# Openings of five phases in a two-layer transformer kernel: order of the first products, and the banks of the first transposes

## What was changed

Each `Norm` is given a list of banks for its transposes: (0, 1, 4, 5, 0, 1, 0, 1) in the feed-forward phases, (0, 1, 2, 3, 0, 1, 0, 1) in `wide`, and a tile waits for the split of the last tile that used its bank. In `ffn_a` and `ffn_c` the `ar` products wait for the split of their own two parts alone; the transposes of the base and up weights follow the `ar` product of tiles 0, 1 and 2, and on DVE the second half's `xn` stand between the splits of the weights; the bias's load comes last. In `ffn_a` the moments of tiles 6 and 7 stand behind the first four `xn`. In `wide` the block of the opening is gone: its work stands ahead of the steps in one block, the first projection follows four transposed tiles, the other four stand between projections, and DVE splits the first `wq` and `wk`, POOL only `wv`.

```diff
--- before.py
+++ after.py
@@ -130,11 +130,16 @@
     moments_rstd_pool(pool, m, 0, 0)
 
 
+def same_bank_ahead(banks, n):
+
+    return max([m for m in range(n) if banks[m % len(banks)] == banks[n % len(banks)]], default=None)
+
+
 class Norm:
 
 
-    def __init__(self, core, name, ctx, begun=True):
-        self.core, self.begun = core, begun
+    def __init__(self, core, name, ctx, begun=True, banks=(0, 1, 0, 1, 0, 1, 0, 1)):
+        self.core, self.begun, self.banks = core, begun, banks
         self.moments = Moments(core, f"{name}_norm")
         self.xn = core.sbuf(f"{name}_xn", [P, NT, D], ctx=ctx)
         sem = lambda n: core.sem(f"{name}_norm_s_{n}")
@@ -142,17 +147,22 @@
         self.s_xn, self.s_t, self.s_hi, self.s_lo = sem("xn"), sem("t"), sem("hi"), sem("lo")
 
     def bank(self, t):
-        return self.core.bank(t % 2)
+        return self.core.bank(self.banks[t])
 
 
 def norm_begin_dve(dve, n, x_ready=None):
 
-    if not n.begun:
-        for t in range(NT):
+    def moments(tiles):
+        for t in tiles:
             if t % X_TILES == 0:
                 dve.wait_ge(x_ready[t // X_TILES], 16)
             moments_tile_dve(dve, n.moments, t)
+
+    if not n.begun:
+        moments(range(0, NT - X_TILES))
     norm_apply_dve(dve, n, FIRST_HALF)
+    if not n.begun:
+        moments(range(NT - X_TILES, NT))
 
 
 def norm_rstd_pool(pool, n):
@@ -180,8 +190,9 @@
 def norm_transpose_pe(pe, n, tiles=range(NT)):
     for t in tiles:
         pe.wait_ge(n.s_xn, t + 1)
-        if t >= 2:
-            pe.wait_ge(n.s_lo, t - 1)
+        ahead = same_bank_ahead(n.banks, t)
+        if ahead is not None:
+            pe.wait_ge(n.s_lo, ahead + 1)
         for k in range(KT):
             ins = pe.transpose(n.bank(t)[:, k * P:(k + 1) * P], n.xn[:, t, k * P:(k + 1) * P], n.core.ident[:])
         ins.then_inc(n.s_t, 1)
@@ -234,8 +245,9 @@
         blocks, width, hi, lo, load = w.parts[n]
         if load is not None:
             pe.wait_ge(w.s_load[load], 16)
-        if n >= len(w.banks):
-            pe.wait_ge(w.s_lo, n - len(w.banks) + 1)
+        ahead = same_bank_ahead(w.banks, n)
+        if ahead is not None:
+            pe.wait_ge(w.s_lo, ahead + 1)
         for k, block in enumerate(blocks):
             rows = block.shape[0]
             ins = pe.transpose(w.bank(n)[:, k * width:k * width + rows], block, w.core.ident[0:rows, 0:rows])
@@ -273,7 +285,8 @@
     with ExitStack() as ctx:
         sb = lambda n, shape, dtype=F32: core.sbuf(f"{name}_{n}", shape, dtype, ctx)
         sem = lambda n: core.sem(f"{name}_s_{n}")
-        norm, ahead = Norm(core, name, ctx, begun=x_in is None), Moments(core, f"{name}_next")
+        norm = Norm(core, name, ctx, begun=x_in is None, banks=(0, 1, 4, 5, 0, 1, 0, 1))
+        ahead = Moments(core, f"{name}_next")
         base_nat = sb("base_nat", [P, KT, D])
         a_nat = sb("a_nat", [P, 1, D])
         r_nat = sb("r_nat", [EXPERTS, D])
@@ -294,22 +307,23 @@
         combine = sb("combine", [P, TB, EXPERTS])
         scaled = sb("scaled", [P, NT, ER])
         st_hi, st_lo = sb("st_hi", [P, 2, P], F32R), sb("st_lo", [P, 2, P], F32R)
-        BIAS, FIRST_B = 3, 4
-        LAST_B = FIRST_B + KT - 1
+        LAST_B, BIAS = 2 + KT, 3 + KT
+        DOWN_PARTS, BASE_PARTS, UP_PART = (0, 1), range(2, 2 + KT), 2 + KT
+        PARTS_BEHIND = {0: (2, 3), 1: (4, 5), 2: (6,), 3: ()}
         w = Weights(core, name,
                     [(a_nat[:, 0, :], a_stack.rearrange("e r c -> (e r) c")),
                      (r_nat[:], w_router),
-                     (base_nat[:], w_base.rearrange("(r p) c -> p r c", p=P)),
-                     (bias[:], b_base.rearrange("(a c) -> a c", a=1).broadcast_to([P, D]))]
+                     (base_nat[:], w_base.rearrange("(r p) c -> p r c", p=P))]
                     + [(b_nat[:, o, :].rearrange("p (e r) -> p e r", e=EXPERTS),
-                        b_stack[:, o * P:(o + 1) * P, :].rearrange("e p r -> p e r")) for o in range(KT)],
+                        b_stack[:, o * P:(o + 1) * P, :].rearrange("e p r -> p e r")) for o in range(KT)]
+                    + [(bias[:], b_base.rearrange("(a c) -> a c", a=1).broadcast_to([P, D]))],
                     [row_tile(a_nat, ar_hi[:, :, 0:ER], ar_lo[:, :, 0:ER], 0, 0),
                      ([r_nat[:, k * P:(k + 1) * P] for k in range(KT)], EXPERTS,
                       ar_hi[:, :, ER:], ar_lo[:, :, ER:], 1)]
                     + [row_tile(base_nat, base_hi, base_lo, r, 2) for r in range(KT)]
                     + [([b_nat[:, o, :] for o in range(KT)], P,
                         up_hi[:].rearrange("p a (k c) -> p (a k) c", c=P),
-                        up_lo[:].rearrange("p a (k c) -> p (a k) c", c=P), LAST_B)], banks=(2, 3, 6, 7))
+                        up_lo[:].rearrange("p a (k c) -> p (a k) c", c=P), LAST_B)], banks=(2, 3, 6, 7, 6, 7, 6))
         s_x = [sem(f"x{n}") for n in range(NT // X_TILES)]
         s_const, s_bias, s_xb, s_chain = sem("const"), sem("bias"), sem("xb"), sem("chain")
         s_ar, s_down, s_gap, s_odds = sem("ar"), sem("down"), sem("gap"), sem("odds")
@@ -353,11 +367,13 @@
             @block.scalar
             def _(act):
                 norm_hi_act(act, norm, FIRST_HALF)
-                weights_hi_act(act, w, w.range())
+                weights_hi_act(act, w, DOWN_PARTS)
                 for half in range(B):
                     for t in range(half * TB, half * TB + TB):
                         act.wait_ge(s_ar, t + 1)
                         act.activation(down[:, t, :], core.bank(2 + t % 2, ER + EXPERTS), ACT.Copy).then_inc(s_down, 1)
+                        if half == 0:
+                            weights_hi_act(act, w, PARTS_BEHIND[t])
                     act.wait_ge(s_gap, half + 1)
                     act.activation(odds[:], gap[:], ACT.Exp).then_inc(s_odds, 1)
                     if half == 0:
@@ -395,8 +411,12 @@
 
                 norm_begin_dve(dve, norm, s_x if x_in is not None else None)
                 norm_lo_dve(dve, norm, FIRST_HALF)
-                weights_lo_dve(dve, w, w.range())
-                norm_apply_dve(dve, norm, SECOND_HALF)
+                weights_lo_dve(dve, w, DOWN_PARTS)
+                norm_apply_dve(dve, norm, SECOND_HALF[0:2])
+                weights_lo_dve(dve, w, BASE_PARTS[0:2])
+                norm_apply_dve(dve, norm, SECOND_HALF[2:4])
+                weights_lo_dve(dve, w, BASE_PARTS[2:4])
+                weights_lo_dve(dve, w, (UP_PART,))
                 dve.wait_ge(s_const, 3)
                 for half in range(B):
                     tiles = range(half * TB, half * TB + TB)
@@ -452,13 +472,13 @@
                     pe.transpose(core.bank(t % 2, P), scaled[:, t, :], core.ident[:]).then_inc(s_st, 1)
 
                 norm_transpose_pe(pe, norm, FIRST_HALF)
-                weights_transpose_pe(pe, w, w.range())
+                weights_transpose_pe(pe, w, DOWN_PARTS)
                 for half in range(B):
                     tiles = range(half * TB, half * TB + TB)
                     for t in tiles:
                         pe.wait_ge(norm.s_lo, t + 1)
                         if t == 0:
-                            pe.wait_ge(w.s_lo, len(w.parts))
+                            pe.wait_ge(w.s_lo, len(DOWN_PARTS))
                         if t >= 2:
                             pe.wait_ge(s_down, t - 1)
                         cols = slice(t * P, (t + 1) * P)
@@ -466,7 +486,13 @@
                             ins = product(pe, core.bank(2 + t % 2, ER + EXPERTS), core.xt_hi[:, k, cols],
                                           core.xt_lo[:, k, cols], ar_hi[:, k, :], ar_lo[:, k, :], k == 0, k == KT - 1)
                         ins.then_inc(s_ar, 1)
+                        if half == 0:
+                            weights_transpose_pe(pe, w, PARTS_BEHIND[t])
                     for t in tiles:
+                        if t == 0:
+                            pe.wait_ge(w.s_lo, UP_PART)
+                        if t == 2:
+                            pe.wait_ge(w.s_lo, UP_PART + 1)
                         if t >= TB:
                             pe.wait_ge(s_out, t - TB + 1)
                         cols = slice(t * P, (t + 1) * P)
@@ -504,7 +530,7 @@
     with ExitStack() as ctx:
         sb = lambda n, shape, dtype=F32: core.sbuf(f"{name}_{n}", shape, dtype, ctx)
         sem = lambda n: core.sem(f"{name}_s_{n}")
-        norm, ahead = Norm(core, name, ctx), Moments(core, f"{name}_next")
+        norm, ahead = Norm(core, name, ctx, banks=(0, 1, 4, 5, 0, 1, 0, 1)), Moments(core, f"{name}_next")
         nat, nat3 = sb("nat", [P, 2 * MT, D]), sb("nat3", [P, KT, M])
         w12_hi, w12_lo = sb("w12_hi", [P, KT, 2 * M], F32R), sb("w12_lo", [P, KT, 2 * M], F32R)
         w3_hi, w3_lo = sb("w3_hi", [P, MT, D], F32R), sb("w3_lo", [P, MT, D], F32R)
@@ -801,7 +827,7 @@
         + [("scores", 4), ("turn", 3), *quarters("exp", 4), ("out", 0), ("lo", 3), ("out", 1), ("out", 2), ("out", 3),
```

(74 more changed lines are left out.)

## What the kernel has to compute

```python
x = x + 0.5 * _L0_ffn_ref(_layernorm(x), W_base, b_base, W_router, A_stack, B_stack)   # ffn_a
x = x + _L0_attn_ref(_layernorm(x), w_qkv, b_qkv, w_out, b_out)                        # alibi
x = x + 0.5 * _L0_ffn_ref(_layernorm(x), W_base, b_base, W_router, A_stack, B_stack)   # ffn_c
x = x + 0.5 * _L1_ffn_ref(_layernorm(x), w12, b12, w3, b3)                             # ffn_d
x = x + _L1_attn_ref(_layernorm(x), wq, wkv, wo)                                       # wide
x = x + 0.5 * _L1_ffn_ref(_layernorm(x), w12, b12, w3, b3)                             # ffn_f
```

```python
# ffn_a, ffn_c: base product plus low-rank experts, 2 of 8 for each token
logits = xf @ W_router.T
topk_p, topk_i = top_k(softmax(logits), 2);  topk_p = topk_p / sum(topk_p)
h   = einsum('nd,erd->ner', xf, A_stack) * combine[..., None]       # rank 16, 8 experts
out = xf @ W_base.T + b_base + einsum('ner,eor->no', h, B_stack) * 2.0
# wide: 32 heads, q 192 wide of which 128 are used in the scores, v 128 wide
q = x @ wq;  k, v = x @ wkv
out = (softmax(causal(q[..., :128] @ k.T * 192 ** -0.5)) @ v) @ wo
```

## The kernel as it stood

| what | value |
|---|---|
| time, median of 3 (lowest, highest) | 1702.0 us (1691.6, 1703.61) |
| profiled execution: its time, its span | 1696.19 us, 1694.5 us |
| busy: PE, DVE, ACT, POOL | 93%, 56%, 38%, 17% of the span |
| first transposes of ffn_a, ffn_c, ffn_d, wide, ffn_f start at | 11.5, 376.5, 442.7, 527.5, 1609.3 us |
| PE busy in 20 to 30, 30 to 40, 40 to 50, 50 to 60 us (ffn_a) | 8.10, 10.00, 9.36, 10.00 us |
| wide: first projection on PE (12 matmuls of 512 columns) | 545.97 to 551.23 us |
| wide: second and third projection, each | 2.9, 2.8 us |

### One profiled run, no edit

How to read it: one execution, slowest core, us unless ns; L and a number is a source line. 1 busy time by engine, 2 the same in 40 slices (tenths; PEclk the granted TensorE clock), 3 DMA queues, 4 the chain that set the end, 5 groups by cost and what they waited for, 6 DMA issues and landing times. The chain is left out here.

```text
span 1694.5 us, 24973 instructions
## 1 busy us (share of the span) xinstructions
PE 1574.4 (93%) x8873; PEld 1279.8 (76%) x8873; DVE 941.7 (56%) x2455; ACT 649.7 (38%) x1296; POOL 292.5 (17%) x327
## 2 busy tenths in 40 slices
PE   6888887769896999999999999999999999999899
PEld 5665343348685888888888888888888888888687
DVE  6646566545535465565565565665655655655642
ACT  2234455522221344344344344343453443443231
POOL 3302332213203021021021020120120120210120
PEclk9998887788997999999999999999999999999989
DMA  3244545221202011011010110110110110100021
GB/s 94 64 132 126 172 133 182 85 63 20 82 0 75 13 50 38 13 50 37 12 50 20 30 50 12 37 50 7 42 50 0 50 38 11 50 12 1 1 81 50
DMA packets 80503, 88.20 MB, mean 52 GB/s; under 512 B 17520, under 2 KB 50544, under 8 KB 80448
## 3 DMA queue, kind: packets, MB, share of 16 engines
q1 hardware_dynamic: 80448, 87.49, 17.2%
HBM read 68.07 MB, written 19.27 MB: 52 GB/s over the span
## 5 line engine op out<-in xcount | busy, mean ns | idle before, releaser
L874 POOL TENSOR_TENSOR wide_wo_lo<-wide_stage_o,wide_wo_hi 128x1024 fp32r<-128x1024 f32 x16 | 38.4, 2402 | 736.4 <-ACT wide_wo_hi L870 736.4
L57 PE MATMUL psum<-wide_wv_hi,xt_hi 128*128 128x256 f32 x512 | 146.7, 287 | 0.6 <-DVE wide_v_lo L1006 0.6
L1580 DVE CUSTOM_DVE_ANT_0 alibi_scrap<-psum,alibi_mask 128x512 f32<-128x512 f32 (+3 forms) x256 | 111.5, 487 | 64.4 <-PE psum L1734 64.0
L58 PE MATMUL psum<-wide_wv_lo,xt_hi 128*128 128x256 f32 x512 | 143.5, 280 | 0.0
L59 PE MATMUL psum<-wide_wv_hi,xt_lo 128*128 128x256 f32 x512 | 143.4, 280 | 0.0
L713 ACT ACTIVATE wide_probs<-wide_probs,wide_shift 128x128 f32<-128x128 f32 (+3 forms) x256 | 140.8, 552 | 6.1 <-DVE wide_shift L704 6.1
L754 ACT ACTIVATE wide_pt_hi<-psum 128x1280 fp32r<-128x1280 f32 x64 | 79.4, 1240 | 149.4 <-PE psum L747 149.4
L999 DVE TENSOR_TENSOR x<-psum,x 128x512 f32<-128x512 f32 x128 | 88.1, 688 | 48.0 <-PE psum L59 44.6
L1493 ACT ACTIVATE alibi_probs<-psum 128x1024 f32<-128x1024 f32 (+1 forms) x96 | 84.7, 882 | 75.7 <-PE psum L1766 75.3
L700 DVE CUSTOM_DVE_ANT_0 wide_probs<-psum,wide_mask 128x128 f32<-128x128 f32 (+3 forms) x256 | 110.4, 487 | 0.0
L57 PE MATMUL psum<-wide_wo_hi,wide_o_hi 128*128 128x512 f32 x256 | 106.8, 417 | 1.6 <-DVE wide_o_lo L1006 1.5
(11 more groups left out here) (316 smaller groups left out, 4006.2 us busy)
## 6 DMA issues: line engine op xcount, KB each, us to landing
wide_stage_q<-L_attn_wq SPq DMA_DIRECT2D x32, 256.0 KB, 3.0
wide_stage_k<-L_attn_wkv SPq DMA_DIRECT2D x16, 512.0 KB, 3.9
wide_stage_v<-L_attn_wkv SPq DMA_DIRECT2D x16, 512.0 KB
wide_stage_o<-L_attn_wo SPq DMA_DIRECT2D x16, 512.0 KB
alibi_ka<-alibi_k_rows SPq DMA_DIRECT2D x32, 200.0 KB
alibi_qa<-alibi_q_rows SPq DMA_DIRECT2D x32, 192.0 KB
alibi_q_rows<-alibi_q_hi SPq DMA_DIRECT2D x16, 256.0 KB
alibi_k_rows<-alibi_k_hi SPq DMA_DIRECT2D x16, 256.0 KB
```

The costliest lines, as they stand in the source:

```text
L57: pe.matmul(out, w_hi, x_hi, start=first, stop=False)
L58: pe.matmul(out, w_hi, x_lo, start=False, stop=False)
L1580: dve.tensor_tensor_reduce(out=qd.scrap[:, topped[0] % 2, 0:keys], in0=qd.natural_bank(step, strip)[:, at:at + keys], in1=qd.mask[:, S - k ...
```

## Timing with the edit

The kernel now needs 1.3% less time.

The changed kernel took 1678.01 us, median of 4 runs (1676.4 to 1679.12), beside 1701.03 us of the kernel before (1691.6 to 1703.61, 4 runs). The ratio is 0.9873, 95% interval [0.9847, 0.9899]: 1.3% faster, 23 us by the medians where 12 were forecast. The profiled executions have spans of 1694.5 and 1674.7 us, 19.8 us apart. In further comparisons the kernel before had medians of 1699.9 us (24 runs, 1691.57 to 1704.7) and 1700.86 us (15 runs); its profiled execution is one of its shorter ones.

What follows compares the result with a forecast made beforehand. PE, 93% busy, was taken to bound the kernel; gains of about 6 us in wide, 2.5 in ffn_a, 2 in ffn_c and 0.7 each in ffn_d and ffn_f summed to 12 us: 1690 us, 8 in 10 between 1680 and 1701.

Steps and rivals of the forecast that it cites:

- The model of the sum: Whole kernel: gaps on PE in the openings are paid in full and only those can be won, 12 us together.
- wide, forecast 6 us: Opening of wide: first projection starts 11.5 us earlier, less moved transposes and 1.5 us of stalls; gains about 6 us.
- The four tiles that move behind it: In wide: four transposed tiles move in between the projections and cost PE 3.9 us, at 1.94 for two.
- POOL and DVE in wide: In wide: DVE's second four xn, 8.00 us beside POOL's splits, keep the wv split beside them; 1.5 us of stalls.
- ffn_a, forecast 2.5 us: In ffn_a: with the earlier moments and banks the phase gains about 2.5 us.
- the gap itself is 1.90 us: In ffn_a, ahead of the ar product: weight transposes only move behind it, leaving a PE gap of 1.90 us to win.
- ffn_c, forecast 2 us: In ffn_c: with the earlier moments and banks the phase gains about 2 us.
- ffn_d and ffn_f, forecast 0.7 us each: In ffn_d and ffn_f: PE's waits for xt_lo, near 0.65 us each, go, gaining about 0.7 us per phase.
- The rival, 1706 us: In wide: DVE hands tiles 4 to 7 over late, projections stall 12 us and more; slower by over 1%: 0.06.

## Review

### Why the prediction was wrong

The direction was right; the size was not: 12 us forecast, 23 measured, and the time lies below the range of 1680 to 1701 us. Faster by over 1% had been given 2 chances in 10. The main cause of the measured outcome is that PE, which sets the pace, does less of `wide`'s and `ffn_c`'s work at half clock: the granted clock (a share of PE's full one) was 0.63 and is 0.86 in the opening of `wide`, and was 0.58 and is 0.83 in that of `ffn_c`. The same 8873 matmuls kept PE busy 1574.4 us before and 1560.9 us after: 13.5 of the 19.8 us between the two profiled executions, and only 6.3 us are PE's idle time. By phase PE was busy 9.7 us less in `wide` and 5.7 in `ffn_c`. That the old openings paid for a half clock was shown by leaving the old order as it was and filling PE's gaps with products that nobody reads. With the clock at 1.00 in the opening the first scores of `wide` came after 26.0 us, not 32.2, and all of `ffn_c` took 58.9 us, not 66.2. The Trainium skill, "TensorE: Matmul & The Clock Gate", section "HAM oscillation — how this bites in real kernels", tells of waits on PE after which the next part of the work starts at the lower clock; the traces agree, with 0.50 behind the waits of 3.9, 1.9, 1.4 and 4.5 us in the old opening of `wide`.

- **The model of the sum failed: a gap was taken to cost its own length, and only gaps could be won.** The prediction added up gaps on PE and, in `wide`, priced the work around them by rows of before, which had been taken at half clock. In these two openings the gaps also held the clock of the work beside them down. That missing term is the larger part of the gain.
- **wide, forecast 6 us.** The first projection was to start 7.0 us behind the first transpose and did so after 6.6: right. The four tiles that move behind it were priced at 3.9 us and cost 2.06, as they ran at full clock; the first projection took 4.4 us instead of 5.3 (529.19 to 533.55). The first scores came 9 us sooner (23.2 against 32.2), and a dip to half clock that stood in the first scores before (564 to 572 us) was not there. So the gaps were forecast well here and the clock was left out: in the opening PE was idle 5.5 us less, near the 6, and busy 3.5 us less on top. With the part on `wide` alone the kernel took 9.6 us less.
- **POOL and DVE in wide.** That POOL's splits stretch `xn` was right: 8.05 us beside three of them, 4.00 beside one. It is worth little: with both splits put back on POOL `wide` took 1.8 us more and the kernel 1679.24 us, 1.2 more, which its noise covers.
- **ffn_a, forecast 2.5 us.** The step "the gap itself is 1.90 us" and is won failed. PE's waits behind the first transpose went from 2.6 us (1.9 and 0.7) to 3.0 (1.7 for the small products' parts, 1.3 for a base part behind the second `xn`). At a clock of 0.99 the phase took 59.3 us before, at 0.96 it took 59.6 after, with PE busy 51.06 and 50.94 us; what was won is the earlier start, 11.5 to 10.2 us, from the moments. Where the phase ran at 0.87 to 0.92 it took 63.7 to 66.1 us in the old order and 63.1 to 64.6 in a new or partly new one, and how much the order gives there was not settled.
- **ffn_c, forecast 2 us, measured 5.3.** The 2 us were given beside `ffn_a`'s and without a row of its own; `ffn_a`'s profile was at 0.99 of the clock, but `ffn_c` opened at 0.58. The phase took 60.9, 60.9 and 61.0 us in the three kernels with the new order and 66.1 to 66.7 in the four with the old one and its gaps. With the weights' old order put back alone, and the banks and moments kept, `ffn_c` took 66.1 us instead of 60.9 and the kernel 1686.33 us: the order did it, not the banks. Between 3.7 and 5.3 us of it are a shorter time for the same PE instructions, by which of two kernels with the new order it is set against.
- **ffn_d and ffn_f, forecast 0.7 us each.** They took 83.4 to 84.2 us with the change and 84.8 to 86.2 without, and 82.4 to 83.2 against 84.0 to 85.3: between 1 and 2 us each. Only the banks are changed there; how much of it is clock was not isolated.
- **The rival, 1706 us,** had `xn` come so late that projections stall 12 us. The stalls came to 1.8 us, one wait ahead of the third projection.

### What to carry to other kernels

Where PE bounds the kernel, read the granted clock of the stretch before pricing its gaps: PE's busy time in a stretch at 0.5 may itself be up for gain; in `wide` and `ffn_c` removing or filling the gaps gave part or all of it back. A second phase with the same code may stand in another clock state than the first (59.3 us at 0.99 and 66.2 us at 0.84 here), so one is no price list for the other. Moving covering work behind a wait bares the wait: look what PE does in that time afterwards.

### What was not expected of the hardware

- Entering a phase at full clock was not enough. With PE kept busy up to `ffn_c` the clock was 0.99 in 378 to 388 us and 0.50 in 390 to 410 us, while PE was busy for 18.05 of those 20 us; with the small gaps in that opening filled too, it was 1.00 throughout the opening. The fall came in 388 to 390 us, behind gaps of 1.87 and 1.06 us. The filled kernel had 1.88 and 0.63 us there, and up to that place it differs in that phase by four added transposes alone. But in the filled opening of `wide` the clock was 1.00 behind gaps of 1.53, 1.05, 1.00 and 1.15 us, so no length of a gap by itself tells whether the clock falls; what does was not found.
- Work that computes nothing shortened its phase by more than it cost (`ffn_c` 66.2 to 58.9 us with 17 instructions more), but with the 26 products in front of it `alibi` took 309.2 and 309.6 us, against 305.6 to 307.7 without. The kernel filled in `ffn_c` took 7.3 us less than the kernel before; the one filled in `wide` 3.4 us less by the medians, which its noise covers.
